# Query and key projections issued after the last scores of their batch, in a gated cross-attention kernel with routed experts

## The edit

TensorE projects the queries and keys of chunk c + 2 after the fourth group of scores and the transposed rows or the router, ahead of the last two groups of weighted values; before, it did so straight after `heads_by_query`. ScalarE takes the high parts after the last exponential of the batch, VectorE the remainders after it has copied the transposed maxima. `transpose_rows` writes bank HB in place of PR, except for chunk 6, and the waits follow. On VectorE `shift`, `variance` and `widen` also change place.

```diff
@@ ScalarE
-                nc.scalar.activation(nTs[:, :], (PR, HB)[c // (NCH - 1)][:, :], ACT.Identity, scale=ns_sb[:, 0:1]).then_inc(a_nT, 1)
+                nc.scalar.activation(nTs[:, :], (PR if c == NCH - 2 else HB)[:, :], ACT.Identity, scale=ns_sb[:, 0:1]).then_inc(a_nT, 1)
...
-                if u == 2 and there(c + 2):
-                    high(c + 2, 0, PR)
-                if u == 3 and there(c + 2):
-                    high(c + 2, 1, PR)
                 if u == 2 and there(c - 1) and c < NCH - 1:
                     rows(c - 1, (2, 3))
...
                 if u == 2 and there(c - 1) and c < NCH - 1:
                     rows_transposed(c - 1)
+                if u == 2 and there(c + 2):
+                    high(c + 2, 0, PR)
...
                 if u == 3 and there(c + 2):
                     middle(c + 2, 0)
                 if u == 3 and there(c - 1):
                     base(c - 1)
+                if u == 3 and there(c + 2):
+                    high(c + 2, 1, PR)
@@ VectorE
                 if real(b - 1):
                     sums(b - 1)
-                if u == 0 and there(c + 2) and c:
-                    shift(c + 2)
...
                 if real(b - 1):
                     divide(b - 1)
-                if u == 2 and there(c + 2):
-                    remainder(c + 2, 0, PR)
-                if u == 3 and there(c + 2):
-                    remainder(c + 2, 1, PR)
...
                     choose_masks(c - 2)
                     choose_sum(c - 2)
+                if u == 0 and there(c + 2) and c:
+                    shift(c + 2)
                 if real(b + 2):
                     maximum(b + 2, 2)
+                if u == 3 and there(c + 3):
+                    variance(c + 3)
                 if real(b + 2):
                     maximum(b + 2, 3)
...
                 if u == 3 and there(c + 3):
-                    variance(c + 3)
+                    widen(c + 3)
                 if real(b + 2):
                     maximum_high(b + 2)
                     maximum_low(b + 2)
+                if u == 2 and there(c + 2):
+                    remainder(c + 2, 0, PR)
+                if u == 3 and there(c + 2):
+                    remainder(c + 2, 1, PR)
...
                 if real(b - 1):
                     add_attention(b - 1)
-                if u == 3 and there(c + 3):
-                    widen(c + 3)
@@ TensorE
                 if n >= 2:
                     pe.wait_ge(d_rq, n + 1)
-                if n >= 3:
-                    pe.wait_ge(a_nT, n - 2)
...
+                if u == 2 and there(c - 1) and c < NCH - 1:
+                    pe.wait_ge(a_nT, c)
                 if u == 3 and there(c - 1) and c < NCH - 1:
                     pe.wait_ge(d_sc, c)
...
-            def transpose_rows(c):
+            def transpose_rows(c, b):
                 pe.wait_ge(a_xn, c + 1)
-                if c == NCH - 1:
-                    pe.wait_ge(d_tp, c)
-                pe.wait_ge(d_rq, min(c + 4, NCH))
-                pe.wait_ge(d_rk, min(c + 3, NCH))
-                pe.wait_ge(a_v, min(c + 3, NCH))
+                if c == NCH - 2:
+                    pe.wait_ge(a_v, NCH)
+                else:
+                    pe.wait_ge(d_on, min(b, B))
+                    if c:
+                        pe.wait_ge(d_tp, c)
                 for k in range(CH):
-                    last = nc.tensor.transpose((PR, HB)[c // (NCH - 1)][:, k * S:(k + 1) * S], xr[:, c % 2, k, 0, 0:D], ident)
+                    last = nc.tensor.transpose((PR if c == NCH - 2 else HB)[:, k * S:(k + 1) * S], xr[:, c % 2, k, 0, 0:D], ident)
...
-                if u == 2 and there(c + 2):
-                    project_q(c + 2, PR)
-                if u == 3 and there(c + 2):
-                    project_k(c + 2, PR)
...
                 if u == 2 and there(c - 1) and c < NCH - 1:
-                    transpose_rows(c - 1)
+                    transpose_rows(c - 1, b)
+                if u == 2 and there(c + 2):
+                    project_q(c + 2, PR)
                 if u == 3 and there(c - 1) and c < NCH - 1:
                     router(c - 1, b)
+                if u == 3 and there(c + 2):
+                    project_k(c + 2, PR)
```

More of the change, by code:

```diff
@@ L1410, in count_rows @@
                 pe.wait_ge(d_slot, (NA, NCH)[p])
+                pe.wait_ge(a_nT, (NA + 1, NCH)[p])
                 pe.wait_ge(d_on, min(b, B))
@@ L1568, in routing @@
                 if t == 4:
-                    transpose_rows(NCH - 1)
+                    transpose_rows(NCH - 1, B)
                 if t == 6:
```

## The computation

```python
def reference(x, ctx_1024, g_xattn, g_ffn, ...):
    x = x + tanh(g_xattn) * attention(layernorm(x), ctx_1024, ctx_1024, ...)   # rope on q and k before Wq and Wk
    x = x + tanh(g_ffn) * experts(layernorm(x), ...)                          # rms_norm, router, top 2 of 8
    return x
...
scores = einsum('bhqd,bhkd->bhqk', Q, K) / sqrt(d_k); attn = softmax(scores)
out = einsum('bhqk,bhkd->bhqd', attn, V) @ Wo.T + bo
...
scores = xn @ w_router.T; top 2 by score, weights from softmax(scores)
h = val * silu(gate); y = h @ w_down.T; out = skip + sum of the two, weighted
```

## Where the time went without the edit

| what | us |
|---|---|
| median of three runs | 452.46 |
| lowest, highest | 450.79, 452.65 |
| the profiled execution: its time, its span | 452.67, 450.9 |
| TensorE matmuls busy | 394.4 (87%) |
| VectorE busy | 305.3 (68%) |
| ScalarE busy | 260.9 (58%) |
| GpSimd busy | 251.8 (56%) |
| one chunk in the loop, from the first maxima of one to those of the next | 27.45 |

### Its profile

One profiled execution on the slowest core, in us unless ns is written; L12 is line 12 of the kernel. 1 busy time (PEld: TensorE's weight loads), 2 busy tenths in 40 slices (PEclk: granted clock), 3 DMA queues, 4 the chain that ended last, 5 costly groups with the idle time before them and its releaser, 6 DMA issues.

```text
span 450.9 us, 13288 instructions
## 1 busy us (share of the span) xinstructions
PE 394.4 (87%) x3805; PEld 267.9 (59%) x3806; DVE 305.3 (68%) x1161; ACT 260.9 (58%) x582; POOL 251.8 (56%) x205
## 2 busy tenths in 40 slices
PE   7655999898889989899897899999899999999991
PEld 3332455565555555656564458777678777777771
DVE  5458577889689898897989645656755555555550
ACT  3230667788577776977685556664455554555540
POOL 3446222314556557563634247877888448876663
PEclk9667799999899999999998769999999999999997
DMA  7170511506549661430611132554555334444320
GB/s 194 41 169 9 141 51 38 155 3 167 169 110 258 199 164 42 107 98 29 182 35 45 39 95 73 64 81 87 102 67 68 51 43 59 58 60 58 33 23 0
DMA packets 57423, 39.07 MB, mean 87 GB/s; under 512 B 8820, under 2 KB 55159, under 8 KB 57367
## 3 DMA queue, kind: packets, MB, share of 16 engines
q1 hardware_dynamic: 43190, 28.47, 24.2%
q0 software_dynamic: 12736, 8.64, 13.7%
q10 hardware_dynamic: 1440, 1.25, 1.2%
HBM read 14.26 MB, written 11.75 MB: 58 GB/s over the span
## 4 chain that ended last, share of the span: by engine, by line
PE 59%; DVE 18%; ACT 7%; issue 7%; SPq 5%; DMA 2%; ACTq 1%; POOLq 0%; POOL 0%; DVEq 0%
PE bank L1562 11%; PE bank L1540 10%; PE bank L1542 10%; DVE nmx L815 6%; PE bank L1552 5%; SPq L248 4%; PE bank L1331 3%; PE bank L1358 3%; ACT pt L570 2%; PE bank L1273 2%; PE bank L1532 2%; PE bank L1274 2%; PE bank L1305 2%; PE bank L1283 2%; PE bank L1318 1%
## 5 line engine op out<-in xcount | busy, mean ns | idle before, releaser
L506 POOL DMA_INDIRECT out<-ys,yi x72 | 112.6, 1564 | 42.0 <-issue 28.1
L422 POOL DMA_INDIRECT slots_dram<-xr,slu x64 | 67.1, 1048 | 62.3 <-ACT pt L570 46.7
L815 DVE TENSOR_REDUCE nmx<-bank 128x4 f32<-128x512 f32 x128 | 81.7, 679 | 7.2 <-PE bank L1305 6.8
L570 ACT ACTIVATE pt<-bank 128x512 f32<-128x512 f32 x128 | 72.5, 595 | 16.5 <-PE bank L1318 15.6
L1562 PEld LDWEIGHTS bank<-wf_sb,hT 128*128 128x128 f32 (+1 forms) x432 | 56.7, 190 | 22.5 <-issue 18.2
L1163 DVE TENSOR_TENSOR hh<-sg,bank 128x352 f32<-128x352 f32 x72 | 37.4, 520 | 47.3 <-PE bank L1542 24.2
L1562 PE MATMUL bank<-wf_sb,hT 128*128 (+1 forms) x432 | 61.2, 278 | 4.5 <-DVE hT L1173 4.5
L714 ACT ACTIVATE ys<-bank,yc 128x128 f32<-128x128 f32 x72 | 26.5, 368 | 63.8 <-PE bank L1562 58.3
L1540 PE MATMUL bank<-wf_sb,xT 128*128 x144 | 56.1, 472 | 0.1
L1542 PE MATMUL bank<-wf_sb,xT 128*128 x144 | 55.0, 464 | 0.0
L1331 PE MATMUL bank<-pt,v 128*9 128x128 f32 x1024 | 50.7, 280 | 3.9 <-ACT pt L570 2.5
(11 more groups left out here) (186 smaller groups left out, 708.9 us busy)
## 6 DMA issues: line engine op xcount, KB each, us to landing
qs<-parts SPq DMA_DIRECT2D x48, 128.0 KB
ks<-parts SPq DMA_DIRECT2D x42, 128.0 KB
xs<-slots_dram SPq DMA_DIRECT2D x72, 66.0 KB, 1.9
wf_sb<-in_wup SPq DMA_DIRECT2D x8, 352.0 KB
x_sb<-in_x SPq DMA_DIRECT2D x8, 256.0 KB, 4.0
ctx_sb<-in_ctx_in SPq DMA_DIRECT2D x8, 256.0 KB, 4.3
out<-x_sb SPq DMA_DIRECT2D x8, 256.0 KB, 2.5
out<-ys,yi POOLq DMA_INDIRECT x72, 3.4
```

Source lines behind the costliest of these rows:

```text
L422: nc.gpsimd.indirect_dma_start(out=slots_dram, out_offset=bass.IndirectOffsetOnAxis(ap=slu[:, c % 2, k, kk:kk + 1], axis=0), in_=xr[:, c % ...
L506: nc.gpsimd.indirect_dma_start(out=out.rearrange("b s d -> (b s) d"), out_offset=bass.IndirectOffsetOnAxis(ap=yi[:, r:r + 1], axis=0), in_ ...
L570: nc.scalar.activation(pt[:, 4 * g:4 * g + 4, :], STB[g % 2][:, :].rearrange("p (h s) -> p h s", h=4), ACT.Exp, scale=SCORE_SCALE).then_in ...
L815: nc.vector.tensor_reduce(nmx[:, b % 2, at:at + 4], SB[g % 2][:, :].rearrange("p (h s) -> p h s", h=4), AX.X, ALU.max, negate=True).then_i ...
```

## Timing with the edit

Run time went up by 0.74%.

The change makes the kernel slower: 455.32 us median (452.53 to 459.62, 13 runs) against 452.65 us (449.06 to 455.30, 13 runs), a ratio of 1.0074 with a 95% interval of [1.0038, 1.011]. That is 3.3 us of 452.65, between 1.7 and 5.0. (The ratio is one of means, so it gives more than the 2.67 us between the medians.)

A forecast was written before the change was run, and what follows sets the result against it. TensorE was taken as nearly the bound in the third and fourth batches of six chunks. About 1.6 us later less 0.6 back, net 1.0 a chunk, made 6 us in all: 458 us, range 448 to 465.

The forecast's parts named there:

- TensorE is nearly the bound in these two batches, and the projection at its old place covered the maxima.: Third and fourth batches, first six chunks: reordering gains at most 1.1 us a chunk; one projection's 1.92 us covered maxima.
- TensorE idles about 0.7 us ahead of the last two groups of scores: Third and fourth score groups: TensorE arrives before their maxima are done and idles about 0.7 us.
- The last scores 0.7 us earlier, the transposed maxima 1.3 us later, the next chunk's first maxima 1.6 us later.: Fourth batch's end: the projection's 1.92 us follows the last scores; VectorE's remainder of 0.75 us follows the transposed maxima.
- 0.6 us a chunk back, in six chunks, from `shift` behind the masks.: Chunk start, VectorE: 0.86 us lost around `shift` during GpSimd's subtraction; moved, it should collide less, returning 0.6 us.
- Net 1.0 us in each of six chunks.: First six chunks: about 1.6 us later less 0.6 us back, 6 us slower in all; experts untouched.
- The rival: Projection fits VectorE's last maxima; waits for high parts and around `shift` go, about 1.2 us a chunk: 445 us; faster 0.27.

## Afterwards

### Why the prediction was right, and where its sizes were off

The kernel got 3.3 us slower where 5.5 were forecast (458 against the 452.46 measured before it), and the median of 455.32 lies in the range of 448 to 465. The direction was right, and the mechanism in the main. That the size came out as near as it did is in part luck: about 1 us of the 3.3 comes from a wait that the forecast did not have.

The main cause is the place of the queries' remainder together with that of the projections. VectorE does the remainder, 0.73 us, between its copies of the transposed maxima and the first maxima of the next batch; TensorE, whose projection used to fill that time, waits for those maxima. This lengthens the step from the third to the fourth batch of a chunk, from copied maxima to copied maxima, from 6.56 to 7.48 us in each of five chunks. Moving this one remainder a batch later in the changed kernel, and nothing else, brought the step to 6.83 us and the time from 1.0074 of the kernel before to 0.9994 (medians 455.32 and 451.19 us). Moving only the projections back, with the remainder still in its new place, brought the step to 6.52 us. So neither place costs the 0.92 us alone: with the remainder out of the way 0.27 us of it is left, and with the projections back the late remainder costs nothing in this step.

Point by point:

- *TensorE is nearly the bound in these two batches, and the projection at its old place covered the maxima.* Right. In the kernel before TensorE was busy all of the 6.56 us from the third to the fourth batch. With the projections back, the step went to 6.52 us with the remainder still late. In the changed kernel TensorE waits 5.4 us in 23 waits for maxima ahead of scores, 1.4 us before. In the first chunk, where TensorE had been busy 5.81 of 6.54 us, the step hardly grew (6.59 us).
- *TensorE idles about 0.7 us ahead of the last two groups of scores, as the projection no longer fills that time.* The size is right, 0.28 + 0.38 us in the fourth batch, but the reason is only half of it. The forecast counted a remainder in the tail behind the fourth batch alone; the queries' remainder in the third batch delays the fourth's first maxima by 0.65 us (1.75 us after the copies instead of 1.10). With that remainder a batch later and the projections as late as the change put them, TensorE did not idle there at all.
- *The last scores 0.7 us earlier, the transposed maxima 1.3 us later, the next chunk's first maxima 1.6 us later.* The first is right: the last scores of the fourth batch came 179.04 - 170.69 = 8.35 us after the third batch's first maxima, and 153.50 - 144.44 = 9.06 before. The transposed maxima came 183.13 - 170.69 = 12.44 us after them where it was 155.81 - 144.44 = 11.37, so 1.07 later: 1.78 us came in between the last scores and the transposed maxima, not the 1.92 of one projection. To the tail behind them the forecast added 0.3 us; it grew by 0.09 (from 2.07 to 2.16 us): the remainder came in with 0.73 us, but `widen`, which had taken 0.75 us beside GpSimd's subtraction, left it. In all 14.60 against 13.44 us, 1.16 more and not 1.6.
- *0.6 us a chunk back, in six chunks, from `shift` behind the masks.* The size was right in three chunks, where the step from the fourth to the first batch fell by 0.62 us. The other three gave nothing back (0.00 to 0.20 us longer): in the first two of the six `shift` and `widen` had taken 0.17 us or less before, and behind the last they do not occur. So the forecast counted 3.6 us where the steps show 1.52. The reason was mostly wrong too. With the projections late and `shift`, `variance` and `widen` at their old places, this step was already down from 7.41 to 6.92 us; moving them gave 0.12 more. Moving them alone in the kernel before gave nothing (ratio 0.9999), because `widen` then stood 1.82 us beside GpSimd and held up the copied maxima.
- *Net 1.0 us in each of six chunks.* Measured 0.44 us for a whole chunk (27.89 against 27.45) where clock and transfers leave both kernels alone.
- *The rival: nothing waits for the transposed maxima, and the waits for the high parts go.* The second half came true, 13.6 us of them, the first did not: VectorE waits 29.3 us for the transposed maxima, 6.9 before.
- *Not seen: the first count of rows, which TensorE makes for the experts late in the loop.* With the rows in bank HB it must wait for ScalarE's copy of them: 0.97 us once, as the runs with the remainder moved show, with and without that wait (steps of 5.95 and 4.98 us). A run of the changed kernel with only these rows in bank PR and the wait gone had the shorter step too, but not a shorter time (457.79 us in 4 runs); half-clock stretches are part of that, the rest is open.

Summed over the loop of the two profiled executions: +4.66 us from third to fourth, -1.52 from fourth to first, and 0.97 for the count, 4.1 us. So the mechanism that was forecast at 6 us gave about 3.1. The measured 3.3 us, between 1.7 and 5.0, agrees with the 4.1. The steps from second to third batch are left out of this sum, as clock and transfers disturb one of them in each profile: that to batch 10 took 10.82 us before, where TensorE waited 2.29 us for a transfer of maxima and then ran at half clock, and 8.11 after; that to batch 14 took 7.43 and 9.40 us, and in the longer one the clock was down as well (0.82). The other four are 0.14 or 0.15 us longer or shorter.

### What to carry to other kernels

A wait that the profile shows on one engine may be covered by another engine's work, and moving the work away uncovers it: before moving a block in the list of a nearly full engine, look at what that block is hiding. Follow the loop of waits between the two engines (here copies, next maxima, scores, transposed maxima) and put nothing into it that can run one batch later. The wait of 13.6 us that the change removed turned into one of 29.3 us on the same engine, so a removed wait counts only if the step from batch to batch gets shorter. And count a gain for those chunks alone in whose rows the loss stands: here it stood in three of six.

### What the runs showed of the hardware

A VectorE instruction on 128x4 numbers in SBUF can last until the GpSimd instruction beside it ends: `widen` took 0.16 us alone, 0.75 us beside the end of a subtraction, and 1.82 us (1.72 in another run) when it began inside a scatter and ran into one; `shift` 0.15 and 1.07 us. The Trainium skill's page "SBUF — State Buffer" (section "Who interferes with whom") says that VectorE and GpSimd share a pair of ports as an exclusive lock, that only some VectorE instructions need that pair, and that in VectorE's two-port modes whoever comes second blocks for the whole instruction. The trace agrees for these two, with the 1.82 us that end 0.03 us after the subtraction's 183.92; in which mode they ran no trace shows.

TensorE's granted clock fell from full to half (2.4 to 1.2 GHz) for some 2 to 4 us at places that differ from run to run. The kernel before shows it too: a wait for the transferred maxima, in the timeline, and the stretch behind it (us, then busy us and instructions of TensorE, its weight loads, VectorE, ScalarE and GpSimd, then clock, DMA share and GB/s).

```profile
113.95 0.41 PE L1318 MATMUL bank<-qs,ks 64*128 64x128 bf16 x8 [2.29 <-DMA qs<-mTs]
```

```profile
114.00:118.00 4.00, 4.00 (x24) 2.33 (x24) 1.74 (x4) 1.09 (x2) 3.50 (x3) 0.57 1.02 292
```

So did the run with the projections back in their old place, behind a wait of 1.73 us (`project_v` took 1.91 us there, 1.06 in the changed kernel). But a wait does not always bring a fall: in that run TensorE waited 1.7 us for the same copy in five chunks, and in four of these steps the clock fell (means of 0.65 to 0.81), in the fifth it stayed at 1.00. In the run without the count's wait TensorE had been busy 2.69 of the 3.00 us ahead of the fall, and the step with it took 1.65 us more. The Trainium skill's page "TensorE: Matmul & The Clock Gate" (section "HAM oscillation — how this bites in real kernels") puts the falls in a matmul kernel down to TensorE's waits for transfers between its work. The fall behind the 2.29 us, a wait for a transfer, agrees; the waits of 1.7 us were for VectorE, and one of the five brought none. For the fall behind the busy stretch, its section "A second HAM failure mode: psum-queue depth-cycling" tells of frequent tiny gaps; whether it was that, no run here shows.
